# Local attention: sums over values of all heads in one group, transposes of q and k ahead of the product with wo

### Which function is being tuned?

```python
def _layer(x, wqkv, qs, ksc, wo, ...):
    h = shift_token(x)                    # second half of the channels one token late
    q, k, v = jnp.split(h @ wqkv, 3, axis=-1)
    q, k, v = (to_heads(q), to_heads(k), to_heads(v))
    q = l2norm(q) * qs
    k = l2norm(k) * ksc
    q, k = rotary_xpos(q, k)
    o = local_attention(q, k, v)          # softmax over 2 x 128 keys, masked
    o = o.transpose(0, 2, 1, 3).reshape(b, n, INNER)
    x = x + o @ wo
    ...
```

### What does the change do?

TensorE does the sums over values of all four head pairs in one group in the middle of the step; the group at the step's end is gone. The product with wo now comes after the transposes of q and k, as the last stage of a step. `pT` has four slots instead of two, and the transposed h (`hT`) three instead of four.

```diff
-        hT = [sb(f"hT_{part}", [P, 4, KD, P + 4], F32R) for part in ("high", "low")]
+        hT = [sb(f"hT_{part}", [P, 3, KD, P + 4], F32R) for part in ("high", "low")]
...
-        pT = sb("pT", [P, 2, 4, P])
+        pT = sb("pT", [P, 4, 4, P])
...
                 def turned_h(n, u):
                     act.wait_ge(h_turned, n + 1)
-                    wait_reuse(act, v_done, n, 3)
+                    wait_reuse(act, v_done, n, 2)
...
                             act.wait_ge(p_turned, (n - skip) * 4 + j + 1)
-                            wait_reuse(act, pv_done, (n - skip) * 4 + j, 2)
-                            nc.scalar.activation(pT[:, j % 2, :, :], ps_p[j % 2][:, :].rearrange("p (j t) -> p j t", j=4),
+                            wait_reuse(act, pv_done, n - skip, 1, 4)
+                            nc.scalar.activation(pT[:, j, :, :], ps_p[j % 2][:, :].rearrange("p (j t) -> p j t", j=4),
                                                  ACT.Identity).then_inc(pT_ready, 1)
...
-                def weigh(*js):
-                    def stage(n, u):
-                        if js[0] == 0:
-                            pe.wait_ge(v_ready, n + 1)
-                            wait_reuse(pe, oT_low, n - skip, 1)
...
-                        for j in js:
-                            pe.wait_ge(pT_ready, (n - skip) * 4 + j + 1)
...
+                def weigh(n, u):
+                    pe.wait_ge(v_ready, n + 1)
+                    wait_reuse(pe, oT_low, n - skip, 1)
+                    low, high, _ = key_slots(n)
+                    windows = (n, n) if n == 0 else (n, n - 1) if n % 3 == low else (n - 1, n)
+                    for j in range(4):
+                        pe.wait_ge(pT_ready, (n - skip) * 4 + j + 1)
+                        for slot in range(2):
+                            vs = windows[slot] % 4 if n or slot == 0 else 3
+                            for e in range(2):
+                                hd = 2 * j + e
+                                last = nc.tensor.matmul(ps_o[DL * e:DL * e + DL, j * P:(j + 1) * P],
+                                                        v[:, vs, hd * DL:(hd + 1) * DL], pT[:, j, 2 * e + slot, :],
+                                                        start=(slot == 0), stop=(slot == 1))
+                        last.then_inc(pv_done, 1)
...
                 tiles([
                     (L_PROJ, project(0, ps_qk[0], q_done)), (L_ATT, scores(0)), (L_LATE, turn_p(2, 3)),
-                    (L_TURN, turn_h), (L_PROJ, project(1, ps_qk[1], k_done)), (L_LATE, weigh(2, 3)),
+                    (L_TURN, turn_h), (L_PROJ, project(1, ps_qk[1], k_done)), (L_LATE, weigh),
                     (L_ATT, scores(1)), (L_PROJ, project(2, ps_hv, v_done)), (L_ATT, turn_p(0, 1)),
-                    (L_LATE, times_wo), (L_QK, turn_qk), (L_ATT, weigh(0, 1))])(pe)
+                    (L_QK, turn_qk), (L_LATE, times_wo)])(pe)
```

More of the change, by code:

```diff
@@ L1343, in turned_h @@
                     act.wait_ge(h_turned, n + 1)
-                    wait_reuse(act, v_done, n, 3)
-                    nc.scalar.activation(hT[0][:, u, :, 1:P + 1], ps_hv[:, 0:D].rearrange("p (k t) -> p k t", k=KD),
+                    wait_reuse(act, v_done, n, 2)
+                    nc.scalar.activation(hT[0][:, n % 3, :, 1:P + 1], ps_hv[:, 0:D].rearrange("p (k t) -> p k t", k=KD),
                                          ACT.Identity).then_inc(hT_high, 1)
-                    nc.scalar.activation(hT[0][:, (u + 1) % 4, 1, 0:1], ps_hv[:, 2 * P - 1:2 * P],
+                    nc.scalar.activation(hT[0][:, (n + 1) % 3, 1, 0:1], ps_hv[:, 2 * P - 1:2 * P],
                                          ACT.Identity).then_inc(hT_high, 1)
@@ L1418, in h_low @@
                     dve.wait_ge(hT_high, n * 2 + 2)
[L1419 to L1422, removed]
+                    nc.vector.tensor_tensor(hT[1][:, n % 3, :, 1:P + 1], ps_hv[:, 0:D].rearrange("p (k t) -> p k t", k=KD),
+                                            hT[0][:, n % 3, :, 1:P + 1], ALU.subtract).then_inc(hT_low, 1)
+                    nc.vector.tensor_tensor(hT[1][:, (n + 1) % 3, 1, 0:1], ps_hv[:, 2 * P - 1:2 * P],
+                                            hT[0][:, (n + 1) % 3, 1, 0:1], ALU.subtract).then_inc(hT_low, 1)
                 def o_low(n, u):
@@ L1551, in stage @@
                         add_products(nc, out[:, :], [
-                            (hT[a][:, u, k, 1 - k:1 - k + P], wqkv[b][:, (3 * k + i) * IN:(3 * k + i + 1) * IN])
+                            (hT[a][:, n % 3, k, 1 - k:1 - k + P], wqkv[b][:, (3 * k + i) * IN:(3 * k + i + 1) * IN])
                             for k in range(KD) for a, b in PARTS_OF]).then_inc(done, 1)
@@ L1603, in turn_p @@
                     return stage
-                def weigh(*js):
-                    def stage(n, u):
-                        if js[0] == 0:
-                            pe.wait_ge(v_ready, n + 1)
-                            wait_reuse(pe, oT_low, n - skip, 1)
-                        low, high, _ = key_slots(n)
-                        windows = (n, n) if n == 0 else (n, n - 1) if n % 3 == low else (n - 1, n)
-                        for j in js:
-                            pe.wait_ge(pT_ready, (n - skip) * 4 + j + 1)
[L1615 to L1623, removed]
+                def weigh(n, u):
[13 more added lines that the diff above has]
+                        last.then_inc(pv_done, 1)
                 def times_wo(n, u):
```

### What did one profiled run look like?

One profiled execution on the slowest core, in us unless ns is written; L12 is line 12 of the kernel. 1 busy time (PEld: TensorE's weight loads), 2 busy tenths in 40 slices (PEclk: granted clock), 3 DMA queues, 4 the chain that ended last, 5 costly groups with the idle time before them and its releaser, 6 DMA issues. The chain is left out here.

```text
span 1814.5 us, 34723 instructions; the slowest of 8 cores (1803.3 to 1814.5 us)
## 1 busy us (share of the span) xinstructions
PE 1494.2 (82%) x12526; PEld 1115.8 (61%) x12526; DVE 1269.1 (70%) x3191; ACT 1003.7 (55%) x2447; POOL 479.1 (26%) x649
## 2 busy tenths in 40 slices
PE   4698885769999799699997986799999966876767
PEld 2366774347787699577876885444444434765657
DVE  3774997569998565599885665388888815853854
ACT  3312430658878554488885442247777743852663
POOL 1262852054453000454540002100000014402310
PEclk9798896889999899899998997869999987988898
DMA  4000100021000100210001002412222102011000
GB/s 106 24 24 18 33 5 1 1 61 35 21 13 6 34 19 1 61 30 25 13 6 29 25 24 82 149 49 72 61 62 71 40 1 82 4 52 61 20 8 15
DMA packets 42858, 65.38 MB, mean 36 GB/s; under 512 B 8426, under 2 KB 26496, under 8 KB 41024
## 3 DMA queue, kind: packets, MB, share of 16 engines
q1 hardware_dynamic: 41472, 62.04, 11.8%
q0 software_dynamic: 288, 0.79, 0.2%
q10 hardware_dynamic: 928, 0.34, 0.1%
HBM read 51.78 MB, written 8.52 MB: 33 GB/s over the span
## 5 line engine op out<-in xcount | busy, mean ns | idle before, releaser
L2243 DVE TENSOR_REDUCE ah_mpart<-ah_ps_m 128x1 f32<-128x1024 f32 x192 | 228.2, 1217 | 54.0 <-PE ah_ps_m L2283 53.9
L2204 ACT ACTIVATE ah_pm<-ah_ps_s 128x512 f32<-128x512 f32 x384 | 204.6, 597 | 60.4 <-PE ah_ps_s L2301 56.0
L1329 POOL TENSOR_TENSOR wa_turned<-wa_by_cos,wa_by_sin 128x1024 f32<-128x1024 f32 x43 | 102.2, 2377 | 281.7 <-DVE wa_by_sin L1444 281.7
L2283 PE MATMUL ah_ps_m<-ah_k_st,ah_q_st 48*128 48x512 f32 x384 | 154.6, 482 | 26.0 <-DVE ah_mpart L2243 14.8
L1380 ACT ACTIVATE wa_pr<-wa_pr,wa_nmx 128x256 f32<-128x256 f32 x336 | 167.0, 509 | 7.8 <-DVE wa_nmx L1492 6.2
L2301 PEld LDWEIGHTS ah_ps_s<-ah_q_st,ah_k_st 50*128 50x128 f32 x512 | 82.7, 191 | 95.4 <-ACT ah_pm L2204 77.0
L2301 PE MATMUL ah_ps_s<-ah_q_st,ah_k_st 50*128 50x512 f32 (+1 forms) x512 | 137.6, 380 | 3.3 <-DMA ah_q_st<-ah_m2T 1.1
L1321 POOL TENSOR_TENSOR wa_rn<-wa_ssm,consts 128x16 f32<-128x16 f32 x43 | 126.7, 2946 | 3.6
L1398 ACT ACTIVATE wa_pT<-wa_ps_p 128x512 f32<-128x512 f32 x168 | 92.2, 597 | 61.0 <-PE wa_ps_p L1600 61.0
L1486 DVE CUSTOM_DVE_ANT_0 wa_pr<-wa_ps_s,wa_mask 128x256 f32<-128x256 f32 x336 | 121.8, 419 | 4.1 <-PE wa_ps_s L1651 3.8
L1600 PE MATMUL wa_ps_p<-identity,wa_pr 128*128 128x128 f32 x672 | 102.8, 288 | 23.0 <-ACT wa_pr L1389 17.4
(11 more groups left out here) (294 smaller groups left out, 4427.1 us busy)
## 6 DMA issues: line engine op xcount, KB each, us to landing
lw_stage<-in_l_w_dram SPq DMA_DIRECT2D x36, 256.0 KB, 3.5
ah_k_st<-k_parts SPq DMA_DIRECT2D x32, 256.0 KB
lw_stage<-in_l_wqkv_dram SPq DMA_DIRECT2D x24, 256.0 KB, 3.1
wa_table_in<-in_l_table_all_dram SPq DMA_DIRECT2D x32, 128.0 KB
k_parts<-ai_parts SPq DMA_DIRECT2D x16, 256.0 KB
ah_k_st<-k_parts SPq DMA_DIRECT2D x32, 128.0 KB
ah_q_st<-q_parts SPq DMA_DIRECT2D x32, 96.0 KB
late<-inner SPq DMA_DIRECT2D x42, 63.5 KB
```

The costliest lines, as they stand in the source:

```text
L1329: nc.gpsimd.tensor_tensor(turned[:, :, :], by_cos[:, :, :], by_sin[:, :, :], ALU.add).then_inc(sum_done, 1)
L2204: nc.scalar.activation(pm[:, i % RING * COLS:(i % RING + 1) * COLS], ps_s[i % 3][:, :], ACT.Exp, scale=DF ** -0.5).then_inc(p_ready, 1)
L2243: nc.vector.reduce_max(mpart[:, u, i // 2, i % 2:i % 2 + 1], ps_m[i % 2][:, :, :].rearrange("p a k -> p (a k)"), AX_X).then_inc(max_done, 1)
L2283: mm = nc.tensor.matmul(ps_m[i // 2 % 2][:, i % 2, :], q_st[MAX_ROWS, u, t * P:(t + 1) * P].bitcast(F32R), k_st[MAX_ROWS, u, ch * COLS:(ch ...
```

### How long did it take before?

| | before |
|---|---|
| time, median of 3 (lowest to highest) | 1819.11 us (1817.64 to 1824.33) |
| profiled execution | 1816.31 us, span of the slowest core 1814.5 us |
| TensorE busy | 1494.2 us (82%) |
| VectorE busy | 1269.1 us (70%) |
| ScalarE busy | 1003.7 us (55%) |
| GpSimd busy | 479.1 us (26%) |

### What happened to the run time?

The edit cost 1.1% of the run time.

The changed kernel took 1841.34 us (median of 6 runs, 1835.12 to 1852.71), the kernel before 1818.76 us beside it. The ratio is 1.0112, 95% interval 1.0083 to 1.0141: slower by about 20 us. The ratio leaves out one run of each kernel (1852.71 and 1921.08 us) in which the cores of one die showed a lower granted clock than those of the other.

The account below looks back on a forecast made before the run. The prediction took an in-order ring on ScalarE and VectorE to bound each step: about +0.1 us in some 32 full steps, +3 us, and nothing at the passes' ends, gave 1821 us, range 1804 to 1835 us.

Parts of the forecast that it names:

- In the short steps at a pass's ends the added sums hide behind the copies of p: Short steps at the ends of the four passes: the added sums over values were to cost nothing, hidden behind copies of p.
- The ring of ScalarE and VectorE: Full steps of local attention: in-order work on ScalarE, then VectorE, closes a step; it grows by about 0.1 us.
- the store of the sums waits 0.43 us: ScalarE's store mid-step: the sums end at 493.20 instead of before ScalarE takes up their store at 492.77.
- the scores start 0.3 us earlier: TensorE's next scores: with work removed ahead of them, they could start about 0.3 us earlier, when kT is ready.
- TensorE would stand idle for the rest: Between the transposes of p and the next scores: beyond the 0.3 us earlier start, time freed on TensorE becomes idle.
- the earlier transposes gain nothing: Transposes of q and k moved earlier: no gain, since ScalarE reaches them only after its exponentials.
- One entry into and one exit from the sums: TensorE, each step: one of each removed, the entry 0.17 us and the exit much the same, 0.33 us together.

### Why was the prediction wrong?

The forecast was 1821 us, in a range of 1804 to 1835 us; the kernel took 1841 us, about 20 us more than before. The main cause of the loss is the grouping of the sums over values. It moved 16 matmuls, 0.88 us of TensorE's work in a full step (the group in the middle took 1.97 us instead of 1.09 us), to where ScalarE soon waits for them, and to the end of each pass, where nothing is left to run beside them. The new order of the transposes and the product with wo has no part in it: alone, it gave 0.9998 of the time before (0.9973 to 1.0023). With the group kept in the middle tiles, the first and last tiles split as before and ScalarE's square of k put ahead of its store of the sums, the ratio came down from 1.0112 to 1.0023 (0.9996 to 1.0050). Of these two edits the split is the larger one by the traces: it took the four passes of local attention (the four calls of `window_attention`) from 700.0 to 693.9 us together, against 687.1 us before the change.

- "In the short steps at a pass's ends the added sums hide behind the copies of p", a term put at nothing: this is the step that failed worst. ScalarE had made its last copy of p and then waited 2.61 us for the sums (core 1, pass 1), where it had waited 0.76 us before. The last group is twice as long and mostly ran at a granted clock of 0.50, the level of 1.2 GHz: it took 2.63 to 3.63 us at 26 of 32 ends (8 cores, four passes) instead of about 1.2 us. At the other six it took 1.97 us, and the last step then took 8.2 to 8.3 us instead of about 9.9 us (6.9 us before the change). In part the clock had fallen before too, one step earlier; net, the ends of the four passes grew by about 2 to 2.6 us each, some 9 us in all, more than the full steps. With only the last tile's sums split as before the last group took 1.18 us again and the passes got 5.3 us shorter in the trace; the run's time was too scattered to show it.

- The ring of ScalarE and VectorE, which closes a step, grows by about 0.1 us, since the store of the sums waits 0.43 us and the scores start 0.3 us earlier: right in its mechanism, but the term was too small. The step grew by 0.18 us where weights are loaded (13.33 to 13.51 us) and by 0.33 us where they are not (13.18 to 13.51 us). The prediction read one step with loading and took it for all. In the kernel after, the exponentials start 3.42 us after the scores where VectorE first spends 0.69 us on cutting weights, and 2.90 us after them where it doesn't; so ScalarE stands about 0.1 us before its store in the first kind of step and 0.60 us in the second. Ten full steps of pass 2 grew from 132.7 to 134.7 us; over both long passes that is about 4 us, where the prediction had 3 us for all four passes.

- Also missed: the store is not the only thing behind the group. With the square of k put in front of the store its wait vanished, and steps fell only from 13.51 to 13.44 us, because v, which TensorE computes later, then came 0.30 us late.

- "TensorE would stand idle for the rest" ahead of the next scores, and the earlier transposes gain nothing: right. The wait for the low part of the transposed k (kT) grew to 0.88 us of matmul time in each full step, and TensorE's busy time fell from 39.63 to 37.38 us in 40 us. One entry into and one exit from the sums, 0.17 us each without a releaser, were saved in each step, as foreseen, but on an engine that then waits. The Trainium skill's page "TensorEngine Tiling (Array Packing)", under Key Properties, says that a change of tiling mode drains TensorE. The 0.17 us in front of and behind the group that went agree with it.

- Not foreseen: in the fourth step of a pass the first tile's sums no longer fill a wait of TensorE. The gap is 2.30 us where there had been 1.09 us; in pass 2 the granted clock then fell to 0.50 on 7 of 8 cores, and the fifth step took 15.11 us instead of 13.33 us. With the first tile's sums split again the gap was 1.08 us and the step 13.33 us.

What stays open: in the two profiled executions about 6 of the 23 us between them lie outside the passes. The unchanged MLP after the last pass went from 51.6 to 54.0 us (medians of 8 cores), and the part before the first pass from 371.5 to 374.7 us; the latter lay between 370.5 and 375.2 us in the other runs with no pattern. In pass 1, four cores after the change and two before it ran at a granted clock near 0.81, with steps of 13.9 to 14.8 us and, on two cores after the change, one of 16.0 us. In the six other profiled runs 0, 0, 2, 2, 2 and 4 cores did, so nothing ties this to the change. On the cores without it pass 1 went from 236.4 to 241.5 us (medians), 5.1 us and not the 6.2 us of all cores.

### What carries over to other kernels?

Before moving work on an engine to another place in a step, find for both places whether that engine or another sets the time there: here 0.88 us of sums left a stretch in which TensorE then waited instead, which gained 0.36 us of a step, and went into a stretch after which ScalarE waits for them, which cost up to 0.71 us. Read more than one kind of step, and price the first and last tiles by themselves; with four passes of 5 to 16 tiles the ends cost more than the steady part. When a wait is filled and the step hardly shrinks, look for the next thing that queues behind the same work.

### What did the runs show of the hardware?

The granted clock of TensorE fell from 1.00 to 0.50 (2.4 to 1.2 GHz) after a gap of 2.30 us in which it had waited for kT, and was back at 1.00 within the following 6 us. The same gap did not always do it: the clock fell after 48 of 70 gaps of 2.28 to 2.31 us at this place, over cores, passes and runs, and after none of 42 gaps of 1.06 to 1.10 us there. A fifth step in which it fell took 14.8 to 15.1 us, and one in which it did not 13.3 to 13.9 us. That a mere reordering could slow TensorE by lowering its clock, and so make 32 matmuls take 3.27 us where 32 in the steady step take 1.97 us, was not expected.
